# Feed-forward of a vision tower: own counts for bank jobs, token transposes in the second product's bank, two exponentials in two stages

### What does this kernel compute?

```python
def _L0_ffn_ref(x, phi, w1, b1, w2, b2):
    logits = jnp.einsum('bnd,esd->bnes', x, phi)
    B, N, E, S = logits.shape
    dispatch = jax.nn.softmax(logits, axis=1)
    combine = jax.nn.softmax(logits.reshape(B, N, E * S), axis=-1).reshape(B, N, E, S)
    slots = jnp.einsum('bnd,bnes->besd', x, dispatch)
    h = jax.nn.gelu(jnp.einsum('besd,edh->besh', slots, w1) + b1[None, :, None, :])
    y = jnp.einsum('besh,ehd->besd', h, w2) + b2[None, :, None, :]
    out = jnp.einsum('besd,bnes->bnd', y, combine)
    return out
...
h = _layernorm(h + _L0_ffn_ref(h, ...), axis=-1)
```

### Which lines change?

Three things change in the feed-forward. A wait on a job of an earlier stage group names that job's own count instead of the count of all jobs before. The token transposes `y` leave the rotation and are written to the last 128 columns of the Z bank, which Z does not use; Z products 0 and 1 wait for their copies. The event `exp` becomes `expt` (4.95, exponential of the transposed logits LT) and `expc` (5.95, exponential of the logits into C), each ahead of a gelu; `dt` moves to 5.96.

```diff
@@ -1031,13 +1031,14 @@
 STAGES = 2 * EXPERTS
 ROTATING = 2
 JOBS = ("y", "l", "t", "w", "cd", "zt")
+IN_TURN = ("l", "t", "w", "cd", "zt")
 
 
 def pair_items():
 
     items = [(item, at - STAGES) for item, at in (
         (("y", 0), 0.5), (("y", 1), 1.5), (("l", 0), 2.5), (("l", 1), 3.5),
-        (("t", 0), 3.55), (("t", 1), 4.65), (("exp",), 4.95), (("dt",), 5.95))]
+        (("t", 0), 3.55), (("t", 1), 4.65), (("expt",), 4.95), (("expc",), 5.95), (("dt",), 5.96))]
     for s in range(STAGES):
         items += [(("h", s), s), (("z", s), s + 1.1), (("ze", s), s + 1.1), (("w", s), s - 1.8),
                   (("w2", s), s + 2.3), (("zt", s), s + 1.4)]
@@ -1045,7 +1046,7 @@
     return items + [(("sum",), 7.95), (("out",), STAGES + 1.35), (("norm",), STAGES + 2.5)]
 
 
-ORDER = ("h", "z", "ze", "w", "w2", "out", "zt", "y", "l", "cd", "t", "exp", "dt", "sum", "norm")
+ORDER = ("h", "z", "ze", "w", "w2", "out", "zt", "y", "l", "cd", "t", "expt", "expc", "dt", "sum", "norm")
 
 def ffn_stage(pairs):
 
@@ -1068,7 +1069,16 @@
 JOBS_BEFORE_0 = len(jobs_of((1,)))
 JOBS_BEFORE_1 = JOBS_BEFORE_0 + len(jobs_of((0, 1)))
 STAGE_JOBS = len(jobs_of((-1, 0, 1)))
-assert STAGE_JOBS % ROTATING == 0
+
+
+def turns_of(pairs):
+
+    return [x for x in jobs_of(pairs) if x[1][0] in IN_TURN]
+
+
+TURNS_BEFORE_0 = len(turns_of((1,)))
+TURNS_BEFORE_1 = TURNS_BEFORE_0 + len(turns_of((0, 1)))
+assert len(turns_of((-1, 0, 1))) % ROTATING == 0
 
 
 class Stage:
@@ -1076,13 +1086,17 @@
 
     def __init__(self, j, parity, pairs):
         self.j, self.parity = j, parity
-        self.events, self.jobs = ffn_stage(pairs), jobs_of(pairs)
+        self.pairs, self.events, self.jobs = pairs, ffn_stage(pairs), jobs_of(pairs)
         self.fixed = isinstance(j, int) and j < 1
+        self.before = jobs_of(((1,) if j == 0 else ()) if self.fixed else (-1, 0, 1))
         if self.fixed:
             self.first = JOBS_BEFORE_0 if j == 0 else 0
+            self.turn = TURNS_BEFORE_0 if j == 0 else 0
         else:
 
-            self.first = JOBS_BEFORE_1 - (JOBS_BEFORE_0 if pairs == (-1,) else 0)
+            last = pairs == (-1,)
+            self.first = JOBS_BEFORE_1 - (JOBS_BEFORE_0 if last else 0)
+            self.turn = TURNS_BEFORE_1 - (TURNS_BEFORE_0 if last else 0)
 
     def times(self, r, per, more):
 
@@ -1098,12 +1112,29 @@
             return self.first + n if self.first + n > 0 else None
         return self.times(-1, STAGE_JOBS, self.first + n)
 
-    def bank(self, n):
-        return (self.first + n) % ROTATING
+    def bank(self, r, ev):
+
+        return (self.turn + turns_of(self.pairs).index((r, ev))) % ROTATING
+
+    def free(self, r, ev):
+
+        turns = turns_of(self.pairs)
+        n = turns.index((r, ev))
+        if n >= ROTATING:
+            return self.job(self.jobs[turns[n - ROTATING]] + 1)
+        before = list(self.before)
+        if not before:
+            return None
+        earlier = [i for i, x in enumerate(before) if x[1][0] in IN_TURN][n - ROTATING]
+        return self.job(earlier + 1 - len(before))
 
     def ready(self, r, *items):
 
-        return self.job(max([self.jobs[r, i] + 1 for i in items if (r, i) in self.jobs], default=0))
+
+        done = [self.jobs[r, i] + 1 for i in items if (r, i) in self.jobs]
+        done += [self.before[r + 1, i] + 1 - len(self.before) for i in items
+                 if (r, i) not in self.jobs and (r + 1, i) in self.before]
+        return self.job(max(done)) if done else None
 
 
 def ffn_phase(nc, a, Y1, ident, out):
@@ -1167,6 +1198,10 @@
 
         ps = ctx.enter_context(nc.psum_tensor("psf", [P, 8, 512], F32))
         HB, ZB, OB, MB = 0, 4, 5, 6
+
+        def bank(g, r, ev):
+            return ps[:, MB + g.bank(r, ev), :] if ev[0] in IN_TURN else ps[:, ZB, HH:512]
+
 
         par_phi = sem("f_par_phi")
         par = sem("f_par")
@@ -1300,9 +1335,9 @@
                     kind, i = ev[0], ev[1] if len(ev) > 1 else None
                     s = (g.parity + r) % 2
                     if kind in JOBS:
-                        n = g.jobs[r, ev]
-                        b = ps[:, MB + g.bank(n), :]
-                        wait(pe, m_cp, g.job(n - ROTATING + 1))
+                        b = bank(g, r, ev)
+                        if kind in IN_TURN:
+                            wait(pe, m_cp, g.free(r, ev))
                     if kind == "h":
                         e, cols = i // 2, slice(HH * (i % 2), HH * (i % 2) + HH)
                         wait(pe, m_cp, g.ready(r, ("w", i), ("cd", e)))
@@ -1316,6 +1351,8 @@
                     if kind == "z":
                         wait(pe, h_act, g.times(r, 2 * STAGES, 2 * i + 2))
                         wait(pe, z_cp, g.times(r, STAGES, i))
+                        if i < 2:
+                            wait(pe, m_cp, g.ready(r + 1, ("y", i)))
                         for c in range(2):
                             for img in range(2):
                                 ins = mm(ps[IMG[img], ZB, 0:HH], CT[:, i // 2 % 2, c, IMG[img]], HF[:, 2 * (i % 2) + c, img, :],
@@ -1337,6 +1374,8 @@
                         ins.then_inc(w_mm, 1)
                     if kind == "y":
                         wait(pe, yp, g.times(r, 1, 1))
+                        if i:
+                            wait(pe, m_cp, g.ready(r, ("y", 0)))
                         ins = nc.tensor.transpose(b[:, 0:P], YP[:, s, P * i:P * i + P], ident[:, :])
                     if kind == "l":
                         wait(pe, m_cp, g.ready(r, ("y", 0), ("y", 1)))
@@ -1394,10 +1433,11 @@
                         act.activation(R[:, i // 2 % 2, 0, HH * (i % 2):HH * (i % 2) + HH], b[:, 0:HH], ACT.Copy).then_inc(w_hi, 1)
                     if kind == "cd":
                         act.activation(D[:, i % 2, 0, :], b[:, 0:SLOTS], ACT.Copy).then_inc(d_hi, 1)
-                    if kind == "exp":
+                    if kind == "expc":
                         wait(act, negmax, g.times(r, 1, 1))
                         wait(act, olink, g.times(r - 2, OLINKS, CS_READ))
                         act.activation(C[:, s, :], LS[:, :], ACT.Exp, bias=mx[:, 1:2]).then_inc(c_ex, 1)
+                    if kind == "expt":
                         wait(act, lt_sub, g.times(r, 2, 2))
                         act.activation(LT[:, :, :, :], LT[:, :, :, :], ACT.Exp).then_inc(lt_ex, 1)
                     if kind == "h":
```

### What does the profiler show before the change?

How to read it: one execution, slowest core, us unless ns; L and a number is a source line. 1 busy time by engine, 2 the same in 40 slices (tenths; PEclk the granted TensorE clock), 3 DMA queues, 4 the chain that set the end, 5 groups by cost and what they waited for, 6 DMA issues and landing times.

```text
span 2764.4 us, 49646 instructions
## 1 busy us (share of the span) xinstructions
PE 2457.7 (89%) x18518; PEld 1598.8 (58%) x18518; DVE 1289.6 (47%) x2922; ACT 1144.3 (41%) x1722; POOL 132.3 (5%) x236
## 2 busy tenths in 40 slices
PE   3999899999989874189999999999999999999998
PEld 1554535445353443167666666666766667666676
DVE  5333242333323235445555555555555555555554
ACT  0445344443535220244544444444444444544443
POOL 3000000000000000200000000000000000000000
PEclk9999999999999885589999999999999999999999
DMA  4435353443605000400000000000000000000000
GB/s 26 52 52 81 46 81 35 70 61 47 89 12 90 0 0 0 101 1 3 1 1 2 1 2 1 1 2 1 2 1 2 2 1 2 1 2 1 1 2 3
DMA packets 70722, 61.03 MB, mean 22 GB/s; under 512 B 42737, under 2 KB 50450, under 8 KB 70623
## 3 DMA queue, kind: packets, MB, share of 16 engines
q1 hardware_dynamic: 59800, 59.32, 14.5%
q10 hardware_dynamic: 10825, 0.31, 0.7%
HBM read 18.58 MB, written 2.41 MB: 8 GB/s over the span
## 4 chain that ended last, share of the span: by engine, by line
PE 48%; ACT 6%; DVE 2%; issue 2%; SPq 0%; DMA 0%; ACTq 0%; POOL 0%; DVEq 0%; POOLq 0%
PE psf L1321 12%; PE psf L1313 10%; PE psf L1352 9%; PE psf L1335 8%; PE psf L1344 3%; PE psf L1327 3%; ACT HF L1407 2%; PE psf L1358 2%; ACT L1400 1%; ACT L1407 1%; PE psf L1361 1%; DVE ZT L1503 1%; ACT C L1400 1%; ACT LT L1402 1%; PE psf L1349 0%
## 5 line engine op out<-in xcount | busy, mean ns | idle before, releaser
L1407 ACT ACTIVATE HF<-psf 128x768 f32<-128x768 f32 x512 | 387.4, 808 | 260.4 <-PE psf L1313 259.8
L1321 PE MATMUL psf<-HF,CT 128*64 128x384 f32 x2048 | 386.9, 499 | 0.0
L1313 PE MATMUL psf<-R,FD 64*128 64x384 f32 x3072 | 340.6, 353 | 44.1 <-DVE ZT L1503 22.6
L1313 PEld LDWEIGHTS psf<-R,FD 64*128 64x128 f32 x3072 | 257.9, 185 | 90.2 <-issue 56.7
L1352 PEld LDWEIGHTS psf<-FW,YT 128*128 128x128 f32 (+1 forms) x1280 | 211.3, 189 | 153.6 <-issue 151.7
L1352 PE MATMUL psf<-FW,YT 128*128 128x384 f32 (+1 forms) x1280 | 293.1, 358 | 1.7 <-DVE LT L1489 1.7
L1335 PE MATMUL psf<-FW,ZT 128*128 128x192 f32 x1536 | 291.9, 325 | 0.7 <-DVE ZT L1503 0.7
L1464 DVE TENSOR_TENSOR R<-psf,R 128x384 fp32r<-128x384 f32 x256 | 142.8, 558 | 292.6 <-ACT R L1394 292.6
L1335 PEld LDWEIGHTS psf<-FW,ZT 128*128 128x128 f32 x1536 | 259.0, 189 | 2.7 <-issue 1.8
L1394 ACT ACTIVATE R<-psf 128x384 fp32r<-128x384 f32 x256 | 125.7, 491 | 325.8 <-PE psf L1352 325.8
L1500 DVE COPY ZS<-psf 128x384 f32<-128x384 f32 x256 | 142.6, 557 | 229.4 <-PE psf L1321 218.6
(11 more groups left out here) (245 smaller groups left out, 2911.1 us busy)
## 6 DMA issues: line engine op xcount, KB each, us to landing
GQ<-G SPq DMA_DIRECT2D x196, 192.0 KB, 5.0
X<-in_x SPq DMA_DIRECT2D x42, 224.0 KB, 5.8
out_tokens<-fo SPq DMA_DIRECT2D x64, 36.8 KB
FW<-in_fw SPq DMA_DIRECT2D x1, 2304.0 KB, 16.1
X<-in_x SPq DMA_DIRECT2D x72, 14.0 KB, 5.7
C<-in_fw SPq DMA_DIRECT2D x2, 384.0 KB
HF<-in_fw SPq DMA_DIRECT2D x4, 192.0 KB
PH<-in_phi SPq DMA_DIRECT2D x1, 512.0 KB, 4.9
```

What stands on the lines that cost most here:

```text
L1313: ins = mm(ps[:, HB + 2 * c + img, 0:HH], D[IMG[img], e % 2, pd, P * c:P * c + P], R[IMG[img], e % 2, pr, cols], start=(n == 0), stop=(n = ...
L1321: ins = mm(ps[IMG[img], ZB, 0:HH], CT[:, i // 2 % 2, c, IMG[img]], HF[:, 2 * (i % 2) + c, img, :], start=(c == 0), stop=(c == 1))
L1407: act.activation(HF[:, 2 * (i % 2) + c, :, :], ps[:, HB + 2 * c:HB + 2 * c + 2, 0:HH], ACT.Gelu_apprx_tanh).then_inc(h_act, 1)
```

### How long did it take before?

| what | us |
|---|---|
| time, median of 3 (2764.55 to 2767.4) | 2765.62 |
| profiled execution, its own time | 2766.21 |
| its span | 2764.4 |
| TensorE busy | 2457.7 (89%) |
| VectorE busy | 1289.6 (47%) |
| ScalarE busy | 1144.3 (41%) |
| TensorE busy in each 200 us from 1200 to 2600 | 191.49 to 191.62 |
| granted TensorE clock there | 1.00 |
| TensorE: last Z transpose of one pair, start | 1825.63 |
| TensorE: slot transpose 1 of the next, start | 1832.89 |
| VectorE: sums of the combine table, first start to last end | 1826.64 to 1829.95 |
| VectorE: mark that LT is ready for its exponential, end | 1811.23 |
| ScalarE: copy of W (L1394), start and length | 1815.15, 0.50 |
| VectorE: subtraction for W (L1464) after it, start and length | 1815.68, 0.56 |
| ScalarE: exp(LT) (L1402), start and length | 1811.60, 0.84 |
| ScalarE, attention to feed-forward: gelu table load 1186.04 to 1187.32, its gelu waits for TensorE until | 1188.10 |

### What happened to the run time?

New time over old: 1.0058, so slower.

The changed kernel takes 2781.39 us (median of 5 runs, 2778.28 to 2783.91) against 2765.45 us for the kernel before on the same chip (median of 5, 2764.51 to 2767.4). The ratio is 1.0058, with a 95% interval of 1.0043 to 1.0072: slower by about 16 us. The profiled execution took 2782.83 us, its span is 2781.1 us, and the granted TensorE clock in the steady part is 1.00 as before.

What follows compares the result with a forecast made beforehand. The prediction took TensorE to set the feed-forward's time; 1.33 us lost against 1.08 regained made 0.25 us per pair, about 8 us over 31 pairs, shaded to +6: 2772 us, range 2754 to 2784.

Steps and rivals of the forecast that it cites:

- The chain that the forecast added up for this stall: ScalarE's load, exp(C), load, gelu, copy of W: slot transpose 0 begins at 1821.75 instead of 1820.42, 1.33 us later.
- the 0.3 given back: In the stage before, gelu after the exponential of LT starts near 1813.46 instead of 1813.76, 0.3 us regained per pair.
- a wait of about 1.6: New TensorE wait at slot transpose 0, about 1.6 us, taking nearly all that the three old waits gave.
- the wait for VectorE's mark: In the earlier stage the load goes ahead of this wait, but exp(LT) still waits for the mark at 1811.23.
- 6.18 us instead of 7.26: 1.08 us back per pair: From last Z transpose to slot transpose 1: own counts and token transposes in the other bank regain 1.08 us per pair.
- the two old waits: First product waits 0.73 us for the old transpose copy, slot transposes about 0.6 us for a bank; removed, not wholly.
- +1.33 - 1.08 = +0.25: Net per feed-forward pair: 1.33 us lost against 1.08 regained, 0.25 us slower, about 8 us over 31 pairs.
- shaded it: The total of about 8 us slower over 31 pairs was lowered to +6 us.
- a pair to repeat every 48.5 us: In the feed-forward TensorE sets the time: each pair repeats every 48.5 us or so, about 2 us of it waiting.

### Why was the prediction right in its direction and short in its size?

The forecast was 2772 us, slower; measured were 2781.39, about 16 us (0.58%) over the kernel before.

**The main cause: two more table loads in the stage of slot transpose 0.** With the exponential into C in a stage of its own, ScalarE runs load, exponential, load, gelu there before it can copy W out of its bank. The slot transpose of the next pair, which needs that bank, waits 1.58 us (before: no wait). That stage grew from 5.66 to 7.30 us, 1.64 us in each pair, and the split gave back 0.32 us in the stage before it. Put alone into the kernel before, the split cost 37.5 us (2800.84 against 2763.37); taken out of the changed kernel, it left 2737.96 us, below the kernel before. With a plain copy instead of the exponential, so that the two loads of 1.28 us are gone and a pass of 1.07 us stays, the changed kernel took 2728.41 us and that wait was gone.

**The chain that the forecast added up for this stall held.** It gave 1.33 us net of the 0.3 given back, and a wait of about 1.6; measured were 1.64 - 0.32 = 1.32 and 1.58. It took 1.28 us for a load, ran the first load ahead of the wait for VectorE's mark, and let ScalarE start the second exponential at once. The trace after shows this order in the earlier of the two stages: load at 1813.54, then 0.72 us idle, then the exponential of LT at 1815.55. The Trainium skill's page "ScalarE: Activation LUTs" (What ACT_TABLE_LOAD costs) gives 1283 ns for the load, as here, and 1380 ns more for a drain, 2.66 us for every switch. Here the instruction behind a load starts 1.29 us after the load does, and the load 0.02 us or less behind the instruction ahead, so no such drain shows. By that page the two added loads would be an estimated 5.3 us instead of 2.57. ScalarE's busy time says the same as the trace: 1223.5 - 1144.3 = 79.2 us for 62 more instructions, 1.28 each.

**The step that failed: "6.18 us instead of 7.26: 1.08 us back per pair" as the whole account of the other two parts of the change, the own counts and the token transposes in Z's bank.** This was the forecast for the stretch from the last Z transpose of one pair to slot transpose 1 of the next. Three things were wrong with it.

- It left out the wait that the new bank brings. The token transposes moved into Z's bank, and the forecast took the wait that Z product 1 must then make to be free. It costs 0.70 us, and its stage went from 6.80 to 7.58 us, because VectorE runs the five instructions of the previous pair's output (1842.75 to 1844.28) ahead of the two copies. Moving that output event behind the copies gave 2757.08 us, about 22 us less. This was the largest mistake: 31 x 0.78 = 24 us.
- The regain itself was too small. Removing the two old waits, of the first product for the old transpose copy and of slot transpose 1 for its bank, gave 0.80 + 0.58 + 0.09 = 1.47 us a pair, not 1.08. The forecast was read from a pair in which VectorE stood still for 0.50 us between the sums and the Z copy; in every second pair it stands still for only 0.12. So the pairs are not all alike: that stage is 6.24 us long in one pair and 5.76 in the next in the kernel after, while before they were 6.63 and 6.54. The stretch that the forecast put at 6.18 us measured 6.07 in the first kind of pair and 5.61 in the second.
- It counted steady pairs alone. In the opening, where the counts of all earlier jobs cover work that has just been issued, the change saves 5.4 us: 41.82 us instead of 47.19 from the first logit copy to the steady order. TensorE's waits of 1.24, 1.03 and 0.91 us there, all for the subtraction of W, give way to one of 0.28: 2.90 us. Most of the other 2.5 us is its clock. From 1188.95 to 1195.42 us the kernel before ran at a granted 0.50 (the level of 1.2 GHz) and took 5.44 us of work, its wait left out; the same instructions ran in the kernel after at 0.77 from 1189.93 and at 1.00 (2.4 GHz) from 1191.98 and took 3.29 us. Before the clock rose, TensorE had waited twice in the kernel before and not at all from 1185.10 on in the kernel after; no run separates the two. The own counts alone save 4.4 us there.

With the right terms a pair comes to +1.32 - 1.47 + 0.78 = +0.63 us, 31 x 0.63 - 5.4 = 14 us, against 16 measured. The forecast had +1.33 - 1.08 = +0.25, and shaded it. That 2781 us still lay within its range of 2754 to 2784 is in part luck: the 24 us that it left out were offset by 31 x 0.39 = 12 us of regain and 5.4 us of opening that it left out too. It also took a pair to repeat every 48.5 us, where the trace before has 49.13; its sum does not use that number.

**What is only argued.** That the 0.50 us idle in every second pair is the jump at the end of the loop, whose body holds two pairs, fits its alternation, but no run changed the loop. That the old waits were needless is shown: with the own counts alone the kernel took 2744.11 us, 0.67% less than before, though of the 0.80 us that they free in one stage 0.30 return in the next as a wait behind VectorE's sums.

### What carries over to other kernels?

Splitting two passes that share a function table into two stages adds a pair of table loads; ask first which copy stands behind them on that engine, and which transpose or product needs the bank of that copy. A wait removed on a rotating bank can return wherever the result went instead: follow the copy engine's own order up to the next reader of the new bank. And add up a periodic kernel over all phases of its period, at least two pairs where the loop body holds two, and its opening apart.

### What did the runs show of the hardware?

- A table load doesn't wait for the semaphore that its activation waits for. In the kernel after it ran from 1813.54 to 1814.82, and its activation then waited until 1815.55. The Trainium skill's page "ScalarE: Activation LUTs" (Step-by-step: what each stage is for) says that the load is placed right before the activation; here it is also ahead of that activation's wait. The engine would have stood idle there, so this load cost nothing.
- In this kernel, where every engine runs in a static order, costs in separate stages added to within 0.02 us a pair: the split cost 1.32 us beside the old waits and 1.30 beside the new ones.
- The parts of the kernel ahead of the feed-forward, unchanged, ended between 1167.20 and 1174.25 us in the seven traces (first logit copy), so a single time near 0.2% says less than the stage lengths, which repeat within 0.02 us or so.
